# Attention with an explicit TensorE order of eight steps, a third buffer of softmax weights, and part of a block's maxima on GpSimd

## What was changed

- TensorE's order is written out for periods of eight steps, with two difference tiles and fourteen packs in each; the two larger packs are the first and the eighth of a period, and the product of the fifth step of a period is made whole, not in halves.
- A third buffer of softmax weights lies in the memory of two input tiles of the first stage.
- VectorE keeps only the joining of a block's maxima, after the first tile of the next block; GpSimd negates and splits them, and refills the slots of the spared packs. The maxima have two buffers.
- The maxima lead by three periods (24 steps) where it was five groups of four steps, and 48 packs, not 40, are made within the projection stage.

The diff, cut:

```
-    LEAD = 5
+    LEAD = 3
...
-    FULL, LESS = 8, 7
-    LARGER = 5
+    SPAN = 8
+    FULL, LESS = 16, 14
+    LARGER = (0, 7)
+    COPY_AT = (1, 9)
+    EXPS_BEFORE = (1, 8)
...
+    WEIGHTS, COPIED = 3, 1
-    CHAIN = 4
-    TURN = 6
+    CHAIN = 5
+    TURN = 3
+    LEADS = [5] * 8 + [4] * 2
...
-        p_sb = sb("a_p", [P, 2, G, TB], F32)
+        p_sb = [sb(f"a_p{s}", [P, G, TB], F32) for s in range(WEIGHTS - 1)]
+        p_sb.append(x_pair[:, :, :, :].rearrange("p n t c -> p (n t c)").rearrange("p (g q) -> p g q", g=G))
...
+            def chain(pit):
+                first = CHAIN * pit
+                pool.wait_ge(s_ch, first + 1)
+                pool.memset(mx[:, pit % 2, 1:G * TT:2, KB - 1:KB], LEAST).then_inc(s_ch, 1)
+                pool.tensor_scalar(m[:, :], m[:, :], -1.0 / SHIFT_UNIT, None, ALU.mult).then_inc(s_ch, 1)
+                pool.wait_ge(s_ch, first + 3)
+                if pit:
+                    pool.wait_ge(s_mx, turn_slot(pit - 1) + 1)
+                pool.tensor_copy(m_parts[:, 0, :], m[:, :]).then_inc(s_ch, 1)
+                pool.wait_ge(s_ch, first + 4)
+                pool.tensor_tensor(m_parts[:, 1, :], m[:, :], m_parts[:, 0, :], ALU.subtract).then_inc(s_ch, 1)
...
-                after(ac, s_pv, it * CH + c - 1)
+                n = it * CH + c
+                if pair == 0:
+                    after(ac, s_pv, n - WEIGHTS + 1)
...
+            def of_block(pit):
+                dve.wait_ge(s_mx, slot(first_pack(2 * (pit + 1)) - 1, 1) + 1)
+                after(dve, s_ch, CHAIN * pit)
+                dve.tensor_reduce(m[:, :], mx[:, pit % 2, :, :], AX.X, ALU.max).then_inc(s_ch, 1)
...
+            for p in range(PERIODS):
...
                 fill(f + 3)
-                peaks(n + 4)
+                peaks(n + 1)
                 fill(f + 4)
                 times_v(c, 0)
-                peaks(n + 5)
                 fill(f + 5)
+                peaks(n + 2)
                 times_v(c, 1)
                 fill(f + 6)
-                peaks(n + 6)
                 times_v(c + 1, 0)
+                peaks(n + 3)
+                fill(f + 7)
                 times_v(c + 1, 1)
-                fill(f + 7)
-                peaks(n + 7)
+                peaks(n + 4)
                 fill(f + 8)
                 times_v(c + 2, 0)
+                fill(f + 9)
+                peaks(n + 5)
+                times_v(c + 2, 1)
+                fill(f + 10)
+                peaks(n + 6)
+                fill(f + 11)
+                times_v(c + 3, 0)
+                peaks(n + 7)
...
+                fill(f + 12)
+                times_v(c + 3, 1)
+                fill(f + 13)
                 peaks(n + 8)
-                fill(f + 9)
-                times_v(c + 2, 1)
+                times_v(c + 4)
                 peaks(n + 9)
+                fill(f + 14)
+                fill(f + 15)
+                times_v(c + 5, 0)
+                peaks(n + 10)
+                times_v(c + 5, 1)
+                fill(f + 16)
+                peaks(n + 11)
+                fill(f + 17)
+                times_v(c + 6, 0)
+                peaks(n + 12)
+                fill(f + 18)
+                times_v(c + 6, 1)
+                fill(f + 19)
+                peaks(n + 13)
+                times_v(c + 7, 0)
+                fill(f + 20)
+                peaks(n + 14)
+                times_v(c + 7, 1)
```

More of the change, by code:

```diff
@@ L319, in stage_attend @@
 def stage_attend(nc, psum, x, wqT, wkT, wvT, bq, bk, q_d, k_d, kd_d, v_d, sums_d, inputs, ahead):
-    LEAD = 5
+    LEAD = 3
     STEPS = ITS * CH
-    GROUPS = STEPS // 4
-    FULL, LESS = 8, 7
-    LARGER = 5
-    PACKS = FULL * LEAD + LESS * (GROUPS - LEAD)
-    FILLS = 9
+    SPAN = 8
+    PERIODS = STEPS // SPAN
+    FULL, LESS = 16, 14
+    LARGER = (0, 7)
+    COPY_AT = (1, 9)
+    EXPS_BEFORE = (1, 8)
+    COPIES = 2 * (PERIODS - LEAD)
+    PACKS = FULL * LEAD + LESS * (PERIODS - LEAD)
+    FILLS = 2 * SPAN + len(COPY_AT)
+    PLAIN = [(t, kb) for t in range(TT) for kb in range(KB) if t % 2 == 0 or kb < 2]
     ST, O, RING, NRING = 0, 4, 5, 3
+    WEIGHTS, COPIED = 3, 1
     TURNED, VALUE = 2, 4
-    CHAIN = 4
-    TURN = 6
-    QUARTET = 4
-    FIRST_LEAD = BLOCKS - FULL * LEAD // QUARTET
+    CHAIN = 5
+    TURN = 3
+    FIRST_LEAD = 6
+    LEADS = [5] * 8 + [4] * 2
     with ExitStack() as ctx:
@@ L361, in stage_attend @@
         ratio = sb("p_ratio", [P, 4, KH], F32)
-        x_sb = [sb(f"p_x{s}", [P, TT, C], F32) for s in range(4)]
+        x_pair = sb("p_x", [P, 2, TT, C], F32)
+        x_sb = [x_pair[:, 0, :, :], x_pair[:, 1, :, :]] + [sb(f"p_x{s}", [P, TT, C], F32) for s in range(2, 4)]
         xn = [sb(f"p_xn{s}", [P, TT, C], F32) for s in range(2)]
@@ L395, in stage_attend @@
         ident = sb("a_ident", [P, P], F16)
-        mx = sb("a_mx", [P, G * TT, KB], F32)
+        mx = sb("a_mx", [P, 2, G * TT, KB], F32)
         m = sb("a_m", [P, G * TT], F32)
@@ L411, in stage_attend @@
         s_pv = sem("a_s_pv")
-        s_rs = sem("a_s_rs")
         s_oe = sem("a_s_oe")
@@ L434, in place, with first_pack @@
             return LEAD + (n - FULL * LEAD) // LESS, (n - FULL * LEAD) % LESS
-        def first_pack(group):
-            return FULL * min(group, LEAD) + LESS * max(group - LEAD, 0)
+        def first_pack(period):
+            return FULL * min(period, LEAD) + LESS * max(period - LEAD, 0)
         def is_larger(n):
-            group, k = place(n)
-            return group >= LEAD and k == LARGER
+            period, k = place(n)
+            return period >= LEAD and k in LARGER
         def tile_of(n):
[L445 to L448, removed]
+            period, k = place(n)
+            if period < LEAD:
+                t, kb = divmod(k, KB)
+            elif k in LARGER:
+                t, kb = 2 * LARGER.index(k) + 1, 2
+            else:
+                t, kb = PLAIN[k - sum(k > at for at in LARGER)]
+            return period // 2, period % 2, t, kb
@@ L450, in turn_before @@
         def turn_before(n):
-            group, k = place(n)
-            return group // 4 - 1 if group and (group % 4, k) == (0, TURN) else None
+            period, k = place(n)
+            return period // 2 - 1 if period >= 2 and (period % 2, k) == (0, TURN) else None
         def slot(n, par):
-            group, k = place(n)
-            return 2 * n + par + max(group // 4 - (group % 4 == 0 and k < TURN), 0)
+            period, k = place(n)
+            return 2 * n + par + max(period // 2 - (period % 2 == 0 and k < TURN), 0)
@@ L460, in turn_slot, with copy_of @@
         def turn_slot(pit):
-            return slot(PACKS - 1, 1) + 1 if pit + 1 == ITS else slot(first_pack(4 * (pit + 1)) + TURN, 0) - 1
+            return slot(PACKS - 1, 1) + 1 if pit + 1 == ITS else slot(first_pack(2 * (pit + 1)) + TURN, 0) - 1
         def larger_pack(p):
-            return first_pack(LEAD + p) + LARGER
+            return first_pack(LEAD + p // 2) + LARGER[p % 2]
+        def copy_of(n):
+            period, k = place(n)
+            return 2 * (period - LEAD) + LARGER.index(k)
@@ L468, in unit, with copies_before @@
+        def copies_before(period, e):
+            return min(2 * period + sum(e >= n for n in EXPS_BEFORE), COPIES)
         def unit(n, pair):
-            return 2 * n + pair + min(n // 4 + 1, GROUPS - LEAD)
+            return 2 * n + pair + copies_before(n // SPAN, n % SPAN * 2 + pair)
         def copy_unit(p):
-            return FILLS * p
+            return FILLS * (p // 2) + COPY_AT[p % 2]
         def pair_of_banks(u):
@@ L481, in lead_pack @@
         def lead_pack(blk, n):
-            return (blk - FIRST_LEAD) * QUARTET + n if blk >= FIRST_LEAD else None
+            if blk < FIRST_LEAD or n >= LEADS[blk - FIRST_LEAD]:
+                return None
+            return sum(LEADS[:blk - FIRST_LEAD]) + n
         block = ctx.enter_context(nc.Block())
@@ L592, in _, with copy_v @@
         def _(pool):
+            def copy_v(u, chunks):
+                for c in chunks:
+                    if c % (CH // G) == 0:
+                        pool.wait_ge(s_v, V_INC * (u * G + c // (CH // G) + 1))
+                    after(pool, s_pv, (u * QB - 1) * CH + c + 1)
+                    pool.tensor_copy(v_st[:, c, :, 0:D],
+                                     v_in[:, u % 2, c, :].rearrange("p (g d) -> p g d", g=G)).then_inc(s_vc, 1)
+            def chain(pit):
[9 more added lines that the diff above has]
+                pool.tensor_tensor(m_parts[:, 1, :], m[:, :], m_parts[:, 0, :], ALU.subtract).then_inc(s_ch, 1)
             def lesser_parts(blk, s):
@@ L598, in lesser_parts @@
                                                   parts[s][:, j, 0, :], ALU.subtract))
+                if first_pack(2) in [lead_pack(blk, n) for n in range(max(LEADS))]:
+                    chain(0)
                 for h in range(KH):
@@ L607, in lesser_parts @@
                                                   ALU.subtract))
[L609 to L616, removed]
```

(118 more changed lines are left out.)

## What the kernel has to compute

```
def attention(x, Wq, bq, Wk, bk, Wv, bv, Wo, bo):
    q = (x @ Wq.T + bq).reshape(B, N, H, D).transpose(0, 2, 1, 3)
    k = (x @ Wk.T + bk).reshape(B, N, H, D).transpose(0, 2, 1, 3)
    v = (x @ Wv.T + bv).reshape(B, N, H, D).transpose(0, 2, 1, 3)
    logits = jnp.einsum('bhnd,bhmd->bhnm', q, k) * float(D) ** 0.5
    attn = jax.nn.softmax(logits, axis=-1)
    h = jnp.einsum('bhnm,bhmd->bhnd', attn, v)
    return h.transpose(0, 2, 1, 3).reshape(B, N, C) @ Wo.T + bo

x = x + attention(layernorm(x), ...)
x = x + feed_forward(layernorm(x), ...)
```

## The kernel as it stood

| | before |
|---|---|
| time, median of 3 | 2947.44 us (2946.85 to 2954.24) |
| profiled execution's own time | 2952.06 us |
| its span | 2950.3 us |
| TensorE busy | 2803.4 us (95%) |
| VectorE busy | 2589.6 us (88%) |
| ScalarE busy | 2508.8 us (85%) |
| GpSimd busy | 328.8 us (11%) |

### Profiler output for the unedited kernel

One profiled execution on the slowest core, in us unless ns is written; L12 is line 12 of the kernel. 1 busy time (PEld: TensorE's weight loads), 2 busy tenths in 40 slices (PEclk: granted clock), 3 DMA queues, 4 the chain that ended last, 5 costly groups with the idle time before them and its releaser, 6 DMA issues.

```text
span 2950.3 us, 68431 instructions
## 1 busy us (share of the span) xinstructions
PE 2803.4 (95%) x25812; PEld 1034.3 (35%) x25812; DVE 2589.6 (88%) x5088; ACT 2508.8 (85%) x2767; POOL 328.8 (11%) x497
## 2 busy tenths in 40 slices
PE   8999999999999999999999999999999999997998
PEld 5552323232232323332322222323323222225776
DVE  7769999999999999999999999999999999963773
ACT  5668999999999999999999999999999999994554
POOL 6760000000000000000000000000000000003551
PEclk9999999999999999999999999999999999998999
DMA  5641010100000000000000000010101010014431
GB/s 177 215 142 48 11 31 11 31 11 27 15 20 18 21 21 21 21 21 21 21 21 21 21 15 27 9 30 11 31 11 31 11 31 11 8 35 145 154 118 43
DMA packets 135307, 124.89 MB, mean 42 GB/s; under 512 B 49872, under 2 KB 117328, under 8 KB 134992
## 3 DMA queue, kind: packets, MB, share of 16 engines
q1 hardware_dynamic: 134992, 120.52, 13.4%
HBM read 72.75 MB, written 47.19 MB: 41 GB/s over the span
## 4 chain that ended last, share of the span: by engine, by line
PE 70%; DVE 14%; DMA 6%; issue 4%; SPq 4%; ACT 2%; POOL 0%; POOLq 0%; DVEq 0%; ACTq 0%
PE psum L971 27%; PE psum L942 16%; PE psum L894 14%; DVE a_mx L753 9%; PE psum L994 4%; PE psum L1364 3%; DMA a_qs<-q_parts 2%; DMA a_ks<-k_parts 2%; PE psum L1003 2%; SPq L152 2%; ACT a_p L671 2%; DVE a_copied L748 1%; PE psum L908 1%; PE psum L1394 1%; SPq L125 1%
## 5 line engine op out<-in xcount | busy, mean ns | idle before, releaser
L671 ACT ACTIVATE a_p<-psum 128x1024 f32<-128x1024 f32 x2048 | 1986.2, 1023 | 209.9 <-PE psum L894 99.3
L753 DVE TENSOR_REDUCE a_mx<-psum 128x1 f32<-128x512 f32 x3092 | 1970.2, 686 | 136.3 <-PE psum L942 120.3
L971 PE MATMUL psum<-a_p,a_vst 128*32 128x256 f32 (+1 forms) x15872 | 1242.4, 397 | 5.8 <-ACT a_p L671 0.9
L894 PE MATMUL psum<-a_qs,a_ks 50*128 50x512 f16 x4096 | 800.9, 383 | 17.2 <-ACT a_p L671 9.1
L942 PE MATMUL psum<-a_ks,a_qs 48*128 48x512 f16 x3594 | 700.4, 380 | 77.9 <-DVE a_mx L748 27.0
L971 PEld LDWEIGHTS psum<-a_p,a_vst 128*32 128x32 f32 x15872 | 341.2, 108 | 596.6 <-issue 518.9
L942 PEld LDWEIGHTS psum<-a_ks,a_qs 48*128 48x128 f16 x3594 | 212.9, 93 | 574.9 <-issue 470.5
L894 PEld LDWEIGHTS psum<-a_qs,a_ks 50*128 50x128 f16 x4096 | 202.6, 93 | 527.4 <-ACT a_p L671 293.6
L748 DVE CUSTOM_DVE_ANT_0 a_copied<-psum,a_copied 128x512 f32<-128x512 f32 x502 | 326.9, 689 | 47.3 <-PE psum L942 33.6
L615 POOL COPY a_vst<-a_vin 128x64 f32<-128x64 f32 x256 | 60.0, 238 | 2247.4 <-PE psum L971 2247.4
L680 ACT ACTIVATE a_copied<-psum 128x1024 f32<-128x1024 f32 x251 | 258.5, 1030 | 0.7 <-PE psum L908 0.5
(11 more groups left out here) (101 smaller groups left out, 1266.0 us busy)
## 6 DMA issues: line engine op xcount, KB each, us to landing
a_qs<-q_parts SPq DMA_DIRECT2D x384, 32.0 KB, 2.1
sums<-a_o SPq DMA_DIRECT2D x256, 34.0 KB
p_x<-x SPq DMA_DIRECT2D x16, 512.0 KB, 5.6
q_parts<-p_parts SPq DMA_DIRECT2D x16, 512.0 KB, 3.3
v_rows<-p_v SPq DMA_DIRECT2D x16, 512.0 KB, 2.7
k_parts<-p_parts SPq DMA_DIRECT2D x16, 512.0 KB, 3.9
a_ks<-k_parts SPq DMA_DIRECT2D x64, 128.0 KB
a_vin<-v_rows SPq DMA_DIRECT2D x64, 128.0 KB, 5.6
```

Source lines behind the costliest of these rows:

```text
L671: ac.activation(p_sb[:, c % 2, 2 * half:2 * half + 2, :], psum[:, at:at + 2, :], ACT.Exp, scale=SCALE).then_inc(s_exp, 1)
L753: dve.tensor_reduce(mx[:, q, kb:kb + 1], psum[:, bank(at), :], AX.X, ALU.max).then_inc(s_mx, 1)
L894: mm = te.matmul(psum[:, pair_of_banks(u) + par, :], ks[row:row + MR, (it // QB) % 2, pair, c * P:(c + 1) * P], qs[row:row + MR, it % QRIN ...
L971: mm = te.matmul(psum[32 * g:32 * g + 32, O, at:at + width], v_st[:, c, g, :], p_sb[:, c % 2, g, at:at + width], start=(c == 0), stop=(c = ...
```

## On the chip

Run time went down by 1.4%.

| | before | after |
|---|---|---|
| time, median | 2947.14 us (4 runs) | 2909.11 us (4 runs, 2904.03 to 2909.91) |
| ratio to before | | 0.9864, 95% interval 0.9843 to 0.9885 |
| span of the profiled execution | 2950.3 us | 2907.9 us |
| a block in steady state | 38.16 us | 37.37 us |

The change made the kernel 38 us faster (1.4%); the forecast was 59 us. A block in steady state is the distance from one block's output copy to the next that most blocks show. The two profiled executions differ by more than the medians, 2950.3 - 2907.9 = 42.4 us.

The account below looks back on a forecast made before the run. No single engine was taken to bound the attention stage; handing over lost up to two microseconds a block. From 2947 us, 62 us less over 62.5 blocks and 3 us back gave about 2888 us, 2835 to 2960 eight times in ten.

Parts of the forecast that it names:

- The third buffer removes ScalarE's wait.: Attention stage: a third weights buffer ends ScalarE's wait for the product with the values, 33.7 us in 1,000.
- A cut costs TensorE 0.21 us, a price to be paid.: Attention stage: product runs cut 29 times a block instead of 27, costing TensorE about 0.21 us each, 0.42 us a block.
- 37.15 us a block, 62 us over the blocks.: Attention stage: a block falls from 38.15 to 37.15 us, near an undisturbed 37.0; over 62.5 blocks 62 us less.
- Eight more packs in the projection stage cost 3 us.: Projection stage: eight further packs of maxima move there, priced by estimate at 3 us added.
- Moving three small operations to GpSimd frees VectorE.: Attention stage: negation and split take three small operations per block off VectorE; GpSimd's latency hides. No separate size given.
- The rival, that VectorE would wait for ScalarE's copies in front of the larger packs and a block take 39 us,: Attention stage: VectorE waits for ScalarE twice in eight steps; with cuts, some 53 us more, 3000 us; slower overall 0.17.

## Review

### Why the prediction was right in direction and too large

The kernel before took 2947 us, the changed one 2909, a ratio of 0.9864 (0.9843 to 0.9885). I had forecast 2888 us within 2835 to 2960, so the direction and the range held, and the gain was 38 us where I said 59.

**The main cause of the gain.** A block of sixteen steps takes 37.37 us where it took 38.16, because TensorE's new order hands VectorE its packs of maxima (two tiles each) at more even distances; it pays only with the third buffer of softmax weights. A table of the two parts shows that neither works alone:

| | two buffers | three buffers |
|---|---|---|
| old order | 2947 us, 38.16 us a block | 2949 us, 38.17 us a block |
| new order | 2965 us, 38.29 us a block | 2909 us, 37.37 us a block |

(The times of the new order hold its longer projection stage, 20 us; the blocks do not.) VectorE needs 1.29 us for a pack of two tiles, and a ring of three banks gives it hardly any stock. The old order put both halves of a product side by side once in four steps, which set packs 1.55 us apart, and VectorE ran dry for about 0.27 us at three of these four places in a block. The new order cuts that product and sets a pack between. One other product in eight steps it makes whole, but with no tile of scores beside it, so that its packs stand 1.32 us apart, and no gap is listed there: it is the distance that counts, not the joining. Joining the halves of just one product in eight steps of the changed kernel set two packs 1.75 us apart, left VectorE idle for 0.46 us and TensorE for 0.65 us, and brought the block to 38.22 us and the kernel to 2961 us. That is a block's whole gain and more. In all kernels of this case a block is long where VectorE waits, whatever it waits for (the share of 1000 to 2000 us that its listed waits take, times a block's length):

| kernel | VectorE's waits, us a block | a block, us |
|---|---|---|
| new order, three buffers | 0.74 | 37.37 |
| the same, packs of the projection stage spread | 0.75 | 37.37 |
| the same as the first, negation and split back on VectorE | 0.62 | 37.50 |
| the same as the first, one product joined | 1.68 | 38.22 |
| new order, two buffers | 1.61 | 38.29 |
| old order, two buffers | 1.73 | 38.16 |
| old order, three buffers | 1.79 | 38.17 |
| the same, new order in a block's first four steps | 1.73 | 38.14 |

VectorE's busy time in a block is nearly the same in all of them (35.8 to 36.1 us, the most with the three small operations back on it), so this table says where the time went; what makes VectorE wait is shown by the runs. The waits fell by 0.99 us and the block by 0.79, since small gaps between reductions took some back. By the timelines the gaps of 0.25 to 0.27 us, three a block, are gone, the one at the turn fell from 0.36 to 0.23 us and the one at a block's first step from 0.51 to 0.48. With three buffers in the old order, cutting one joined product made its four steps 9.02 us long where a neighbour with a joined one took 9.26, but the same edit delayed another pack by 0.22 us, and the block stayed at 38.14 us. No run cut all joined products of the old order and changed nothing else; the two rows of the table of four also differ in where the difference tiles stand, in the work moved to GpSimd and in how far the maxima lead.

**"The third buffer removes ScalarE's wait."** It did: 33.7 us of waiting for the product in 1,000 us went to nothing. But the buffer alone, in the old order, gave a ratio of 1.0002 (0.9992 to 1.0011). ScalarE then waited for the next scores instead, 80.9 us where it was 37.5. The wait was real, but ending it alone gained nothing; with the new order the buffer is needed, for with two buffers ScalarE waits 73.7 us for the product.

**"A cut costs TensorE 0.21 us, a price to be paid."** As a price on the kernel's time this had the wrong sign, and it is the step of the reasoning that failed. I read the price of a run from TensorE's busy time, as if TensorE's work set the pace, having just said that no single engine did. Joining one product in eight steps made the kernel 52 us slower. TensorE's own saving was as priced: it was busy for 474.46 of 500 us where it had been 491.24, which is 36.27 us of a block where it was 36.71, 0.22 us for each of two cuts. But VectorE stood for 0.46 us at each of them. The Trainium skill, "Perfetto Trace Analysis", section "Identifying the Most-Contended Engine", says that matmul busy time is not a good measure of how close one is to roofline, because pipelined matmuls look smaller in the trace. No run here tests that reason.

So the direction came out right partly by luck. Of the two sources that I named for the gain, the buffer alone gave nothing and the work moved to GpSimd 0.13 us a block; what brought most of it, by the gaps that went, was the cutting of the joined products, which I had booked as a cost.

**"37.15 us a block, 62 us over the blocks."** The block came to 37.37 us; 61 blocks gained 52.5 us. I took the best undisturbed four steps (9.25 us) as what the new order would come near. It came to 9.34 us for four steps, without the disturbed stretches of 9.43 and 10.22 us. The attention stage's start and its last two blocks gave 10 us more, which I had not counted, so that stage gained 62 us in all. That this equals the forecast's 62 us is chance: two misses of some 10 us cancel. At the start the kernel before sends four packs in a row, and ScalarE stands for 3.64 us until the next scores; the changed kernel sends one there, and ScalarE stands for at most 0.80 us. How much of the 10 us that is, and how much the eight packs that this stage no longer makes, was not tried.

**"Eight more packs in the projection stage cost 3 us."** That stage grew by 19.9 us. This is the term of the sum that was mis-sized, and with the blocks' sum right by chance it is the whole of what is missing: 59 us forecast less 17 is 42, which is the difference of the two profiled executions (the medians differ by 38). I priced the packs' work; most of what they cost was their place. The fifth pack of a block stood directly behind the fourth, while VectorE was normalising, and TensorE stood for 1.3 to 2.0 us in each of eight blocks, 12.8 us together, until a bank was free. With the same five packs spread over the block the stage ended 12.3 us earlier and the kernel took 2896.6 us, a ratio of 0.9817 (0.9803 to 0.9832) to the kernel before. The other 7.6 us were not separated.

**"Moving three small operations to GpSimd frees VectorE."** True and small: with them back on VectorE a block took 37.50 us and the kernel 2912 us, which the intervals do not set apart from 2909. GpSimd's latency hid, as I had said: its chain took 1.0 us and was done 1.7 us before TensorE loaded the result.

**The rival, that VectorE would wait for ScalarE's copies in front of the larger packs and a block take 39 us,** did not come: 0.8 us of such waits in 1,000 us of the changed kernel. With two buffers of weights in the new order it does (11.7 us, and 38.29 us a block).

### What to carry to other kernels

Where two engines pass tiles through a ring that holds barely more than one pack, look at the distance between the producer's packs and compare it with the consumer's time for one: a run of other work that stretches one distance beyond it can cost the difference each time, and cutting the run can pay although the producer then does more. A buffer that ends a visible wait can bring nothing until the order of the other engine uses the freedom, so try the buffer and the order as a table of four. When work is moved ahead into an earlier stage, price its place there besides its length: see what the consumer is doing at that moment.

### What the runs showed that I had not expected

- Taking work away from TensorE (one run of products fewer in eight steps) made the kernel 52 us slower, 2961 against 2909 us.
- A pack that came late held up both engines, VectorE for 0.46 us and then TensorE for 0.65 us. Only the first is seen in the time: two such places a block make 0.92 us, and the block grew by 0.85 us.
- GpSimd's operations on 16 columns took 0.20 to 0.26 us each, against 0.17 us on VectorE with the work back there. The first and the last of the chain in the changed kernel:

```profile
1534.24 0.11 POOL L628 MEMSET a_mx<- 128x8 f32 x1 [36.42 <-DVE a_m L767]
...
1535.04 0.22 POOL L635 TENSOR_TENSOR a_mparts<-a_m,a_mparts 128x16 f16<-128x16 f32 x1
```

  The whole chain on GpSimd took 1535.26 - 1534.24 = 1.0 us, and TensorE, which loaded the result at 1536.99 us, had other work until then.
